# Moving the shared expert's chunks in a fused attention and mixture-of-experts kernel: first layers one stage sooner, seven chunks ahead of the routed experts

**Profile.** How to read it: one execution, slowest core, us unless ns; L and a number is a source line. 1 busy time by engine, 2 the same in 40 slices (tenths; PEclk the granted TensorE clock), 3 DMA queues, 4 the chain that set the end, 5 groups by cost and what they waited for, 6 DMA issues and landing times.

```text
span 393.0 us, 10435 instructions
## 1 busy us (share of the span) xinstructions
PE 332.5 (85%) x2691; PEld 257.8 (66%) x2692; DVE 294.0 (75%) x1318; ACT 214.4 (55%) x586; POOL 159.7 (41%) x195
## 2 busy tenths in 40 slices
PE   3893099998307879899999989999999999999995
PEld 3683096998104544464645558999999999997464
DVE  3785898999990797879879335777777776776886
ACT  2575546775100777787640116666666666661990
POOL 8400010000000016777776772666665656666000
PEclk9998555555557998999999999999999999999999
DMA  8800379979022002232227974555555546436997
GB/s 257 259 31 4 93 209 297 319 126 217 32 67 59 3 2 95 100 107 108 108 99 231 242 241 141 178 179 163 170 161 166 152 122 182 149 122 258 415 377 247
DMA packets 48803, 63.72 MB, mean 162 GB/s; under 512 B 10550, under 2 KB 40572, under 8 KB 47743
## 3 DMA queue, kind: packets, MB, share of 16 engines
q1 hardware_dynamic: 41679, 46.30, 40.6%
q0 software_dynamic: 6864, 16.86, 12.3%
q10 hardware_dynamic: 224, 0.12, 0.2%
HBM read 34.94 MB, written 30.28 MB: 166 GB/s over the span
## 4 chain that ended last, share of the span: by engine, by line
PE 51%; DVE 23%; ACT 10%; DMA 7%; issue 5%; POOL 2%; ACTq 1%; SPq 1%; POOLq 0%; DVEq 0%
PE psT L1282 9%; PE psC L1282 8%; PE psT L1292 8%; PE psT L1171 8%; PE psD L1272 4%; ACT back L962 3%; DVE V L1547 2%; DMA back<-results 2%; POOL slot_rows L705 2%; PE psD L1069 2%; PE psD L1142 2%; DMA xk<-in_x 2%; DVE mask L1541 2%; DVE A L1553 2%; DVE A L1554 2%
## 5 line engine op out<-in xcount | busy, mean ns | idle before, releaser
L705 POOL DMA_INDIRECT slot_rows<-stage,slot x64 | 62.1, 970 | 31.4 <-issue 16.5
L1171 PE MATMUL psT<-x2T,sw 128*128 128x512 f32 x128 | 57.7, 593 | 0.5 <-DVE silu L1578 0.5
L721 POOL DMA_INDIRECT results<-ys_near,idx x40 | 39.2, 981 | 30.5 <-issue 20.1
L1292 PE MATMUL psT<-w,hgT 128*128 x158 | 47.3, 382 | 0.6 <-DVE ys_far L1869 0.6
L721 POOL DMA_INDIRECT results<-ys_far,idx x39 | 38.2, 981 | 20.5 <-issue 15.6
L1282 PE MATMUL psT<-xsT,w_now 128*128 128x128 f32 x320 | 42.3, 275 | 0.0
L1282 PE MATMUL psC<-xsT,w_now 128*128 128x128 f32 x312 | 41.2, 275 | 0.0
L1171 PEld LDWEIGHTS psT<-x2T,sw 128*128 128x128 f32 x128 | 23.4, 191 | 24.0 <-issue 22.9
L1282 PEld LDWEIGHTS psT<-xsT,w_now 128*128 128x128 f32 x320 | 39.0, 192 | 0.1
L1282 PEld LDWEIGHTS psC<-xsT,w_now 128*128 128x128 f32 x312 | 38.0, 192 | 0.1
L941 ACT ACTIVATE w_now<-w 128x256 f32 x79 | 32.4, 411 | 6.1 <-issue 5.8
(11 more groups left out here) (317 smaller groups left out, 753.1 us busy)
## 6 DMA issues: line engine op xcount, KB each, us to landing
xs<-slot_rows SPq DMA_DIRECT2D x79, 129.0 KB
back<-results SPq DMA_DIRECT2D x8, 1024.0 KB, 12.7
slot_rows<-fill SPq DMA_DIRECT2D x32, 129.0 KB, 5.8
xk<-in_x SPq DMA_DIRECT2D x4, 1024.0 KB, 10.0
out<-xk SPq DMA_DIRECT2D x7, 512.0 KB, 8.4
w<-in_L_ffn_We SPq DMA_DIRECT2D x1, 2048.0 KB, 13.2
b<-in_L_ffn_be SPq DMA_DIRECT2D x1, 2048.0 KB, 13.2
slot_rows<-stage,slot POOLq DMA_INDIRECT x64
```

The lines of the kernel that those rows point to most:

```text
L705: pool.indirect_dma_start(out=slot_rows, out_offset=bass.IndirectOffsetOnAxis(ap=slot[:, w, T:T + 1], axis=0), in_=stage[:, T, :], in_offs ...
L721: pool.indirect_dma_start(out=results, out_offset=bass.IndirectOffsetOnAxis(ap=idx[:, u:u + 1], axis=0), in_=ys(u), in_offset=None, bounds ...
L1171: mm = pe.matmul(psT[m][w][:, :, :].rearrange("p a b -> p (a b)"), (sw1, sw3)[w][:, c, m * P:(m + 1) * P], x2T[:, g, c, :], start=(c == 0) ...
L1292: pe.matmul(psY[c % 2], hgT[:, (c - 2) % 4, :], w2f[:, bass.ds(e, D)], start=True, stop=True).then_inc(y_done, 1)
```

**Timings so far.**

| | before |
|---|---|
| time, median of 3 runs | 397.77 us (396.32 to 398.79) |
| the profiled execution, its own time | 394.93 us |
| its span | 393.0 us |
| TensorE busy | 332.5 us, 85% |
| VectorE / ScalarE / GpSimd busy | 294.0 / 214.4 / 159.7 us |
| TensorE busy, 130 to 140, 140 to 150, 160 to 170 us | 8.88, 6.56, 8.18 of 10 us |
| TensorE busy, 230 to 240 us | 8.60 of 10 us |
| ScalarE and VectorE busy, 370 to 380 us | 10.00 and 7.68 of 10 us |
| share of the DMA engines, 360 to 380 and 380 to 390 us | 1.01 and 0.84 |
| scatters into slot_rows (GpSimd) | 64, 970 ns each |
| Silu of a shared chunk's half (ScalarE) | 16, 684 ns each |
| matmul of a shared first layer | 128, 593 ns each |

**Task.**

```python
def _gate(xf, gate_w, gate_b):                    # 16 experts in 4 groups, 2 groups and 2 experts kept
    orig = softmax(xf @ gate_w.T)
    scores = orig + gate_b
    ...
    _, idx = jax.lax.top_k(scores, 2)
    return jnp.take_along_axis(orig, idx, axis=1), idx

def _L0_ffn_ref(x, ...):
    weights, idx = _gate(xf, gate_w, gate_b)
    combine = (one_hot(idx, 16) * weights[..., None]).sum(1)
    h = silu(einsum('td,edi->tei', xf, We1) + be1) * (einsum('td,edi->tei', xf, We3) + be3)
    y = einsum('te,ted->td', combine, einsum('tei,eid->ted', h, We2) + be2)
    z = (silu(xf @ ws1 + bs1) * (xf @ ws3 + bs3)) @ ws2 + bs2      # the shared expert, inner width 256
    return (y + z).reshape(shape)

x = x + _L0_xattn_ref(ctx, layernorm(x))          # warping path, scatter-add of ctx rows
x = x + _L0_ffn_ref(layernorm(x), ...)
```

**Patch.** Each chunk's first layer moves one stage forward: chunk 0 into stage 0, where its first part stands ahead of the ranks (and so of the first scatter) and the other parts between gathers; chunks 1 to 3 into stages 1 to 3. After stage 3 come second and first layers in turn: 2, 4, 3, 5, 4, 6, so seven first layers and five second layers stand ahead of the routed experts, where it was six and five. Chunk 7's first layer and three second layers stay behind them. The product of chunk 6's second half moves into the first step of VectorE's expert pipeline. The mask copies of stages 2 and 3 that VectorE made go to ScalarE, in another order; VectorE's products of chunk 0 stand inside the selection of stage 1. Most of the warm-up matmuls go. ys_far moves from the silu buffers to chunk 5's part of x2T, so ScalarE's wait on the result scatters in the tail goes.

```diff
@@ -47,8 +47,7 @@
 ROUND = 1.5 * 2.0 ** 23
 GT = 8
 LAG = 2
-EARLY = 5
-AHEAD = 1
+EARLY = 7
 CONSTS = 10
 
 
@@ -229,10 +228,9 @@
     x2T_at = cursor[0]
     x2T = place("x2T", [P, TOK // 512, KC, 512], at=cursor)
     diag = place("diag", [P, 2, 4, P], at=[x2T_at + 4 * size([P, KC, 512], F32)])
-    silu_at = cursor[0]
     silu = place("silu", [P, 2, MS, 512], at=cursor)
     assert cursor[0] <= front_end, (cursor[0], front_end)
-    ys_far = place("ys_far", [P, 4, D], at=[silu_at])
+    ys_far = place("ys_far", [P, 4, D], at=[x2T_at + 5 * size([P, KC, 512], F32)])
     b2 = place("b2", [P, E, WD], at=[prev_at])
     cursor = [stage_at]
     xs = place("xs", [P, 8, ROW], at=cursor)
@@ -303,7 +301,7 @@
     LOOPS = (SLOT_TILES - 16) // 8
 
     def silu_half(g):
-        return (g if g < 6 else g + 1) % 2
+        return g % 2
 
     def pipeline(eng, step):
         for c in range(-2, 15):
@@ -546,7 +544,7 @@
                 at = sp.snap(sp_row[e % 4], min_val=e * RG, max_val=e * RG + TOK)
                 sp.dma_start(slot_rows[bass.ds(at, P), :], fill[:, :]).then_inc(filled, 16)
 
-            sp.wait_ge(h_ready, 2 * 4)
+            sp.wait_ge(h_ready, 2 * 4 + 1)
             sp.dma_start(b2[:, :, 0:D], be2.partition_broadcast(P)).then_inc(biases_loaded, 16)
 
             def load_slots(i, u):
@@ -680,11 +678,11 @@
             pool.iota(tile_row[:, :], [[P, SLOT_TILES]], base=0, channel_multiplier=1,
                       allow_small_or_imprecise_dtypes=True).then_inc(tables_ready, 1)
 
-            gathered_by = {1: 15, 2: 17, 3: 18, 5: 20, 14: 23, 16: 25, 17: 26, 21: 28, 30: 30, 31: 31, 32: 32}
-            turned_by = {6: 5, 8: 6, 10: 7, 12: 8, 22: 9, 23: 10, 25: 11, 27: 12, 36: 13, 38: 14, 39: 15, 41: 16}
-            ranked_by = {13: 2, 29: 3, 43: 4}
-            h_by = {9: 1, 28: 4, 42: 6, 47: 7, 48: 8, 54: 9, 56: 10, 62: 11}
-            z_by = {19: 1, 34: 3, 35: 4, 50: 5, 51: 6, 58: 7, 60: 8}
+            gathered_by = {1: 15, 2: 17, 4: 18, 5: 19, 7: 20, 14: 23, 16: 25, 17: 26, 21: 28, 30: 30, 31: 31, 32: 32}
+            turned_by = {8: 5, 10: 6, 12: 7, 14: 8, 22: 9, 23: 10, 25: 11, 27: 12, 36: 13, 38: 14, 39: 15, 41: 16}
+            ranked_by = {15: 2, 30: 3, 44: 4}
+            h_by = {9: 2, 28: 6, 42: 8, 51: 9, 54: 10, 60: 11, 62: 12}
+            z_by = {19: 1, 34: 3, 35: 4, 46: 5, 48: 6, 55: 7, 57: 8}
 
             for T in range(TILES):
                 if T % GT == 0:
@@ -852,12 +850,12 @@
             for b in range(B):
                 act.dma_start(*mask_rows(b, 1, *MASK_READS[-1])).then_inc(mask_in_act, 16)
 
-            def mask_turns(g):
+            def mask_turns(g, j):
                 act.wait_ge(mask_turned, g + 1)
-                act.activation(maskT[:, GT * g + 4:GT * g + 8, :].rearrange("i t p -> i (t p)"),
-                               turned_bank(g, 1), ACT.Copy).then_inc(maskT_act, 1)
-
-            mask_turns(0)
+                act.activation(maskT[:, GT * g + 4 * j:GT * g + 4 * j + 4, :].rearrange("i t p -> i (t p)"),
+                               turned_bank(g, j), ACT.Copy).then_inc(maskT_act, 1)
+
+            mask_turns(0, 1)
             act.wait_ge(const_ready, CONSTS)
             act.activation(stage[:, :, D:D + 1], ids[:, :].unsqueeze(2), ACT.Copy).then_inc(ids_staged, 1)
 
@@ -879,7 +877,7 @@
             def shared_silu_half(g, m):
                 act.wait_ge(h_ready, 2 * g + m + 1)
                 if g >= 2:
-                    act.wait_ge(z_ready, 2 * (g if g == 6 else g - 1))
+                    act.wait_ge(z_ready, 2 * (g - 1))
                 act.activation(silu[:, silu_half(g), m, :], psT[m][0][:, :, :].rearrange("p a b -> p (a b)"), ACT.Silu,
                                bias=sb1[:, m:m + 1]).then_inc(silu_ready, 1)
 
@@ -894,9 +892,7 @@
                                    accum_out=sm[:, 2, T:T + 1]).then_inc(squared2, 1)
 
             act.wait_ge(shared_small, 96)
-            squares(*range(4))
-            mask_turns(1)
-            squares(*range(4, GT))
+            squares(*range(GT))
             for g in range(TILES // GT):
                 s = slice(GT * g, GT * g + GT)
                 n = GT * (g + 1)
@@ -905,26 +901,41 @@
                 act.wait_ge(log2_ready, g + 1)
                 act.activation(sm[:, 1, s], sm[:, 3, s], ACT.Exp, scale=-0.5).then_inc(std2_ready, 1)
                 squares(n, n + 1)
+                if g == 0:
+                    mask_turns(1, 1)
                 exponentials(g)
-                for pair in range(GT // 2):
-                    stage_tile(GT * g + 2 * pair)
-                    if pair:
-                        turned2(GT // 2 * g + pair - 1)
-                    stage_tile(GT * g + 2 * pair + 1)
-                    if pair == 1:
-                        squares(n + 2)
-                turned2(GT // 2 * g + GT // 2 - 1)
                 if g == 0:
-                    mask_turns(2)
+                    for T in range(4):
+                        stage_tile(T)
+                    turned2(0)
+                    mask_turns(2, 0)
+                    turned2(1)
+                    mask_turns(2, 1)
+                    for T in range(4, GT):
+                        stage_tile(T)
+                    squares(n + 2)
+                    mask_turns(3, 0)
+                    turned2(2)
+                    mask_turns(3, 1)
+                    turned2(3)
                 else:
+                    for pair in range(GT // 2):
+                        stage_tile(GT * g + 2 * pair)
+                        if g == pair == 1:
+                            for m in range(MS):
+                                shared_silu_half(0, m)
+                        if pair:
+                            turned2(GT // 2 * g + pair - 1)
+                        stage_tile(GT * g + 2 * pair + 1)
+                        if pair == 1:
+                            squares(n + 2)
+                    turned2(GT // 2 * g + GT // 2 - 1)
                     for m in range(MS):
-                        shared_silu_half(g - 1, m)
+                        shared_silu_half(g, m)
                     if g < TILES // GT - 1:
                         act.preload_act_table_set("natural_log_exp_and_others")
                 squares(*range(n + 3, n + GT))
-                if g == 0:
-                    mask_turns(3)
-            for g in range(TILES // GT - 1, EARLY + AHEAD):
+            for g in range(TILES // GT, EARLY):
                 for m in range(MS):
                     shared_silu_half(g, m)
 
@@ -964,15 +975,11 @@
                     ins.then_inc(scaled_rows, 1)
 
             scale_rows(1, 0, 1)
-            shared_silu_half(6, 0)
+            shared_silu_half(7, 0)
             scale_rows(2, 0, 1)
-            shared_silu_half(6, 1)
+            shared_silu_half(7, 1)
             scale_rows(3, 0, 1)
-            for u in range(4, 8):
-                act.wait_ge(res_out[u], 16 * len(range(u, SLOT_TILES, 8)))
-            shared_silu_half(7, 0)
             scale_rows(4, 0, 1)
-            shared_silu_half(7, 1)
             scale_rows(5, 1)
             scale_rows(6, 1)
 
@@ -1117,9 +1124,10 @@
                 turn_mask(T)
 
             def gather(T):
-                if T % GT == 0:
+                if T in (0, GT):
                     pe.wait_ge(maskT_ready, T // GT + 1)
-                    pe.wait_ge(maskT_act, T // GT + 1)
+                elif T % 4 == 0:
+                    pe.wait_ge(maskT_act, (T - 4) // GT + 1 if T < 2 * GT else T // 4 - 1)
                 if T == 2:
                     pe.wait_ge(x_gate_ready, 1)
                 if T >= GT:
@@ -1160,12 +1168,12 @@
             def shared_h_part(g, m, w):
                 if w == 0:
                     if g == 0:
-                        pe.wait_ge(maskT_ready, B)
-                        pe.wait_ge(maskT_act, B)
-                    elif m == 0 or g > 2:
+                        pe.wait_ge(maskT_ready, 1 + m)
+                        pe.wait_ge(maskT_act, 4 + 2 * m)
+                    elif m == 1 and g in (2, 3):
+                        pe.wait_ge(z_used, 2 * (g - 1))
+                    else:
                         pe.wait_ge(act_ready, 2 * g - 1 + m)
-                    else:
-                        pe.wait_ge(z_used, 2 * g)
                     pe.wait_ge(x2T_ready, 2 * g + 2)
                 for c in range(KC):
                     mm = pe.matmul(psT[m][w][:, :, :].rearrange("p a b -> p (a b)"),
...
@@ -1215,32 +1223,37 @@
                 gather(T)
                 if T % GT < 4:
                     first = 2 * GT + T // GT * GT + 2 * (T % GT)
+                    if T % GT == 2:
+                        pe.wait_ge(maskT_act, T // GT + 1)
                     turn_mask(first)
                     turn_mask(first + 1)
-            warm_up(6, psD[1])
-            for n in range(3):
-                turn2(n)
-                warm_up((4, 4, 0)[n], psD[1])
+            warm_up(2, psD[1])
+            turn2(0)
```

(82 more changed lines are left out.)

**Forecast.** The prediction took GpSimd's scatters and TensorE, nearly gapless between 120 and 235 us, as the bound, with TensorE limiting the scatters' gain. Sum: 397.8 - 2.0 (experts' start) - 0.5 (tail) = 395.3 us, range 391.8 to 398.3.

**Outcome.** The kernel now needs 1.2% more time.

| | before | changed |
|---|---|---|
| time, median of 10 runs each | 397.11 us (393.28 to 398.79) | 401.89 us (399.48 to 402.66) |
| ratio to before, 95% interval | | 1.012, 1.0081 to 1.0159 |
| the profiled execution, its own time | 394.93 us | 400.54 us |
| its span | 393.0 us | 398.3 us |
| mean granted clock of TensorE | 0.885 | 0.879 |

The kernel became slower by 1.2%, or 4.8 us between the medians. In the profiled executions the routed experts start 4.6 us later (their first gated transpose at 241.37, it was 236.76) and take as long as before; the rest of the 5.3 us of span comes in the tail, which is 0.6 us longer.

What follows compares the result with a forecast made beforehand.

Steps and rivals of the forecast that it cites:

- After stage 3 the work stays six blocks: TensorE between stage 3 and the experts: three first layers of 7.1 us and three second layers of 3.8, some 33 us.
- ends near 235 as before: TensorE's six blocks after stage 3, begun at 202.0, end near 235; with stage 1's gain, near 233 to 234.
- With about 2 us won in stage 1: Stage 1, with Silu's table load off its end: TensorE's blocks end near 233 to 234, experts start some 2 us sooner.
- counter-case: Stage 1: chunk 0's Silus, table load and products delay staging and routing 3 us; about 399 us, no separate chance given.
- about 2.5 us in sum: GpSimd's scatters: gates open sooner, worth 1.3 + 1.0 us, perhaps 0.4 before the first scatter; TensorE limits what counts.
- slack: 0.5 us: Tail: one first layer, two Silus and two products go, but VectorE's wait and transfers leave a gain of 0.5 us.

**Why the prediction was wrong: an order that made TensorE wait and cool, a gate inside stage 1, and transfers behind the scatters.**

The forecast was 395.3 us, a gain of 0.6%; measured were 401.9 us, a loss of 1.2% (ratio 1.012, 1.0081 to 1.0159). The main cause is that TensorE, behind the last of the four stages, now waits for VectorE to read a small result in a shared PSUM bank (a part of the memory that matmuls write to) and then works at the lower clock. Together with a new wait in stage 1 this makes the routed experts start 6.1 us later: 117.7 us behind TensorE's first transpose of the path masks, where it was 111.6. (The masks arrive at 123.5 to 125.4 us, by execution, so times are counted from there.) The parts add up in the two traces: 1.5 us in stage 1, 2.9 us of later start after stage 3, and 2.3 us of TensorE at the lower clock, less 0.6 us that fall into idle time that was there before.

1. *"After stage 3 the work stays six blocks", which "ends near 235 as before"* (a block is the first or second layer of one chunk of the shared expert). This is the step that failed most. The number of blocks was right and their order was overlooked. Before, a first layer came first behind the count of rows per expert, and it writes other PSUM banks. Now the second layer of chunk 2 comes first, and it writes the very bank in which the count lies, so TensorE must wait until VectorE has read it: 4.25 us of idle, start at 204.95 instead of 202.00. The wait stood in the code before as well, where it had always been met by the time it was reached. The blocks ended at 239.6 instead of 234.4. With the count moved to a free bank and the wait left out, the layer started at 200.8 and ran at the full clock, the experts started 2.7 us sooner behind the ranking of the last stage's rows, and the time was 400.4 us, ratio 1.0091 (1.0058 to 1.0123); this interval overlaps that of the changed kernel. Not all 5.2 us (2.9 and 2.3) came back, as the next second layer then waited 2.64 us for VectorE's add, and the last scatter landed late (point 5). The Trainium skill, "Perfetto Trace Analysis", section Optimizing Tensor Performance, advises that independent matmul groups rotate through different PSUM banks so that one's evacuation overlaps the next's matmuls; the traces agree: TensorE stood 4.25 us for a result of 16 columns in the bank of the next layer, and not at all with the result in another bank.

2. *The clock.* The prediction had no term for it, though the change takes away the warm-ups. For 4.25 us TensorE did nothing, and the granted clock of 200 to 210 us fell from 1.00 to 0.66: the second layer of chunk 2 ran largely at 1.2 instead of 2.4 GHz and took 6.25 us instead of 3.9. With 18 warm-up matmuls (work whose result nobody reads) in the wait, and nothing else changed, it took 3.9 us, and the time was 399.8 us, ratio 1.0068 (1.0046 to 1.009), which is 2.1 us less than the changed kernel's 401.9 (the intervals of the ratios just overlap; the way from the ranking of the last stage to the experts is 2.3 us shorter in the trace, 39.0 instead of 41.3). The Trainium skill, "TensorE: Matmul & The Clock Gate", section "Part 1: The HAM clock gate", says that the throttled state is the default and activity releases it; this pair of traces agrees, with a granted clock of 0.66 behind the idle wait and 1.00 with the wait filled.

3. *"With about 2 us won in stage 1".* It lost 1.5. The table load of chunk 0's Silu did leave the end of the stage (it ran from 162.42 before and runs from 151.10 now), but chunk 0's product now gates chunk 1's first layer through the PSUM bank, and that product stands late in VectorE's selection: TensorE was idle for 0.89 us at it in the trace, and started that layer 30.6 instead of 29.1 us behind the first mask transpose. Some 0.5 of the 1.5 us lie ahead of this wait, where chunk 0's first layer stands now; their cause wasn't isolated. All later stages carried the shift (74.9 to 76.4 us at the ranks of stage 3, the last one, where the rows are ranked by expert). With the count in its own bank, chunk 0's Silu and product cut to 8 columns and the product placed earlier, the shift shrank to 0.4 us and the time to 397.6 us, ratio 1.0021 (0.9991 to 1.0052): nearly the whole loss was gone, and no gain in its place. The prediction's counter-case named just these two Silus and products and gave about 399 us, but saw them delay routing and scatters; what they delayed was TensorE.

4. *The scatters, "about 2.5 us in sum".* The last one was issued 3.6 us later instead (107.3 us behind the first mask transpose, 103.7 before). Both idle times of GpSimd that the change was to close (1.63 and 1.35 us) are gone, and two longer ones opened (2.86 and 3.54 us), since GpSimd's waits are for TensorE's progress, which was late. The first scatter came no sooner (20.4 us behind the first mask transpose, 20.3 before). The late scatters weren't the cause of the loss, however: with seven of these waits moved to later scatters and one left out, the last one was issued 3.0 us sooner, and the time stayed (402.4 us, ratio 1.0134, 1.0099 to 1.0168).

5. *What could be won at all.* The prediction had the experts wait for the last scatter to land and be read back, but its sum let these transfers take what they took before, whenever the scatter is issued. Before the change TensorE's blocks ended at 234.4, and the transposes waited until 235.73 and 236.76 for rows to be read back; the last scatter had needed 3.8 us to land. With a sixteenth of the expert biases' load in the kernel before, the experts started 1.1 us sooner, and it took 392.5 us, ratio 0.9907 (0.988 to 0.9935), 3.9 us less, of which the traces show only these 1.1 at the experts' start. With the count in its own bank the last scatter needed 6.4 us to land, and the experts started 38.6 us behind the ranks of stage 3, where it was 36.8 before the change. So it is likely, though not shown, that even without the new waits little would have come of TensorE's earlier work.

6. *The tail, "slack: 0.5 us".* The sign was wrong by a little: from the last expert matmul to the end it takes 34.7 us instead of 34.1. One first layer less stands there, but TensorE waits for others: it idles for 4.1 us and then for 1.6 until the last results land, and then runs the last layer partly at the lower clock (0.69 granted in 380 to 390 us). With warm-ups in both gaps that layer was 2.3 us shorter, but the results landed 0.5 us later and the end came 4.7 instead of 3.3 us behind the last matmul, so the stretch took 34.3 us (the time was 401.1 us, ratio 1.0104, 1.0034 to 1.0174).

What stays open: the medians differ by 4.8 us where the two traces, freed of the masks' arrival, differ by 6.7 (6.1 and 0.6), and cutting chunk 0's Silu and product on top of the count's own bank gave 2.8 us by the ratios where the traces have 1.2 in the stages. Single executions of one kernel lie up to 5.5 us apart. Three of the eight traces have one layer at the lower clock, 1.7 us longer, that other traces ran at the full clock behind nearly the same idle time, and this is part of the spread. The trace with the count in its own bank is of the fastest of its five executions (mean granted clock 0.888, the others 0.875 to 0.879), so it may show too little of that kernel's usual time. The warm-ups weren't tried together with the count's own bank, so what all repairs give together is open.

**What to carry to other kernels.**

When blocks of equal length swap places, compare what each must wait for at its new place, above all small results that share a PSUM bank with it: a wait that was always met can become the longest one. Where filler matmuls are taken away or an engine's work is moved off, look for the idle stretch that this opens, and price what follows at the lower clock. And before work is moved ahead of a common start, check with one small run whether transfers set that start.

**What the runs showed of the hardware.**

- Behind 4.25 us of idle time TensorE ran at 1.2 GHz for most of the next layer in all three traces that have it: the layer took 6.25 us in that of the changed kernel, where it takes 3.9 us at 2.4 GHz; with the wait filled and 0.35 us of idle left it stayed at 2.4 GHz.
- Shorter idle times gave either: behind 2.64 us, with the count in its own bank, the next second layer took 3.9 us, and behind 2.62 us, with chunk 0's Silu and product cut as well, the same layer took 5.6 us.
- The time from the issue of the last scatter to its landing was 3.8 us in the trace of the kernel before and 6.4 in that with the count in its own bank, at DMA shares of 1.07 and 1.09 in 220 to 230 us. What makes the difference wasn't isolated. With a sixteenth of the biases' load the share was 0.47, and the experts' transposes did not wait for the first rows.
